# Three-pass value products and another order of loads in the first slots of a cross-attention and mixture-of-experts layer

## The chip, the cores and the metric

The kernel runs on one core of a Trainium2 chip. The metric is the device time of one execution, in microseconds; three runs of the kernel before gave 3285.74, 3287.03 and 3287.69 us, median 3287.03.

## The reference

Two residual layers are applied to x of shape (64, 128, 512): cross-attention over a context of shape (64, 128, 128), then a mixture of eight experts of which each row takes two.

```python
x = x + xattn(layernorm(x), ctx, Wq, w_kc_q, w_kc_kv, W_qr, W_kr, Wo)
x = x + ffn(layernorm(x), router_w, w1, w2, w3)

# xattn: 16 heads of 128, latent sizes 384 (queries) and 128 (context), 64 reduced
q_big = rope(einsum('bshk,hkq->bshq', (x @ Wq.T).reshape(B, S, 16, 128), w_kc_q))
kv_r  = rope(ctx)
q_r   = einsum('bshq,hqr->bhsr', q_big, W_qr)
k_r   = einsum('bld,hdr->bhlr', kv_r, W_kr)
attn  = softmax(einsum('bhsr,bhlr->bhsl', q_r, k_r))
ctx_c = einsum('bhsl,bld->bhsd', attn, kv_r)
out   = einsum('bhsd,hkd->bhsk', ctx_c, w_kc_kv) -> (B, S, 2048) @ Wo.T
```

The last two products with weights, w_kc_kv and Wo, are folded into one matrix for each head, `w_kc_kv[h].T @ Wo[:, h].T` of 128x512, called the head's value product below. It does not depend on the data rows.

## The kernel before

The 64 batch rows are 16 groups of four, and the 16 heads are eight pairs. One slot works on one pair of one group, so that there are 128 slots (`STEPS`), numbered n = 8 g + p, and three more in which the pipeline runs out; 16 further ones hold what is left of the experts. A slot is a software pipeline: for pair n it computes the queries (`query`, one for each side, that is for each head of the pair) and expands them to 384 (`expand`), for pair n-1 the reduced keys and queries (`keys`, `reduced_queries`), for pair n-2 scores, softmax, transposed probabilities and mixed context, and for pair n-3 the product with the value matrix (`out_product`, four of them, b = 0 to 3), which is added to `acc`.

Nearly every product is made in three passes: each operand is split in a high part, rounded to fp32r, and a low part, the rest, and `three_passes` (L1268 to L1270) issues high x high, high x low and low x high. The weights are split in slots -1 to 7. ScalarE (ACT) writes the high part of wq (`split_hi` 0 and 1, for the two sides) and kcq (`split_hi` 2 and 3), GpSimd (POOL) the low part (`split_lo`, L648), and SyncE (SP) stores both to DRAM (`store_wq`, `store_kcq`) from where later groups load them. `split_hi` waits for the DMA of the raw weight. The value products are different: `v_product` (L1291) is one fp32 matmul with raw inputs `kc_kv_raw` and `wo_raw` into the bank `ps_rows`; ACT and VectorE (DVE) split its result (`v_hi` L743, `v_lo` L1102) into `v_ring`. `value_pair` places pairs 0 and 1 in slots 0 and 1, and pairs 2 to 7 in slots 4 to 9, two products in a slot. Side 1 uses the same bank as side 0 and so waits for `v_lo` of side 0.

The order on each engine is written out by hand: each engine has its own `slot(t)`, and its instructions run in that order, each waiting for counters of other engines. What stands behind a waiting instruction on its engine waits too. This holds for ACT, where `exponentials`, `take_q`, the `split_hi` calls and `take_k_r` share a queue, and for SP, which issues every load and store of the attention in order: a store that waits for `split_lo` holds up the loads behind it. Fragments that matter:

```python
# ACT, slot: take_q(t,0); split_hi(p,3); exponentials(t,0); take_q(t,1);
#            split_hi(next,0); exponentials(t,1); v_hi(t,0); take_k_r(t); ...
# DVE, slot: ... row_stats; rest_of_q(t,0); ... rope_halves(n-1,1); inverses(t,0);
#            rest_of_q(t,1); add_out(t,2); inverses(t,1); rope_whole(n,0); v_lo(t,0)
# SP, end of slot 1: load_kcq; qr_w[:, 2:H]; acc, two halves; then slot 2: x_rows; wq, wq
```

`rest_of_q` is L1107, `rope_whole`, `rope_last` and `rope_halves` are L1149 to L1164, `exponentials` L832. Before slot 0 the first context is rotated on POOL (`rotate_context(0)`, L636 to L642). Slot 2 is one of two slots in which `reduced_queries` stands ahead of the transposed probabilities.

## Time and profile before

| | |
|---|---|
| median of three runs | 3287.03 us (3285.74 to 3287.69) |
| the profiled execution's own time | 3288.68 us |
| its span, first to last instruction | 3286.9 us |
| TensorE matmul busy | 3255.6 us, 99% of the span |
| VectorE, GpSimd, ScalarE busy | 2488.6, 1846.5, 1266.4 us |
| mean granted TensorE clock | 0.997 of full speed |
| slots 0, 1, 2 and 3 begin at | 13.55, 28.06, 52.49 and 83.29 us |
| slots 4 to 9 begin at | 106.01, 130.39, 154.37, 178.35, 202.33, 226.31 us |

A slot begins where the first matmul of `query(t, 0)` does. Busy shares are of the whole span; the change touches only its first 250 us, so what matters there are the stretches by slot, in which the sum of idle time, and the granted clock (1.00 is 2.4 GHz, 0.50 is 1.2 GHz), can be read. A matmul's duration in the rows is its time in the pipeline; what it costs is the distance from its start to the next one's.

### The profile page before, as it was taken

The page shows a single profiled execution, that of the slowest core. Times are in us where ns is not written, and L with a number is a line of the kernel's source. Part 1 is how long each engine was busy: PE and PEld are TensorE (multiplying, and loading weights), DVE is VectorE, ACT ScalarE, POOL GpSimd, SP SyncE. Part 2 cuts the span into 40 slices and gives each one's busy share as a digit, 9 for nine tenths or more (in the row PEclk, how much of TensorE's full clock was granted, in tenths as well). Part 3 has the DMA queues.
Part 4 walks back from the last instruction along what each step waited for, and adds up shares of the span by engine and source line. Part 5 has one row for each costly group of instructions (what it writes and reads, how often), then busy time and mean ns, then how long its engine had stood idle before and what let it go on. Part 6 is the DMA issues. An engine that isn't in the chain of part 4 may idle for free.

```text
span 3286.9 us, 47021 instructions
## 1 busy us (share of the span) xinstructions
PE 3255.6 (99%) x17050; PEld 2364.1 (72%) x17050; DVE 2488.6 (76%) x4460; ACT 1266.4 (39%) x3590; POOL 1846.5 (56%) x1548
## 2 busy tenths in 40 slices
PE   6999999999999999999999999999999999999999
PEld 4777777777777777777777777777777777774444
DVE  5777878787877878787878778787878787764443
ACT  3443433434343434334343434343343434342322
POOL 5765646474655556464746555564647465435444
PEclk8999999999999999999999999999999999999999
DMA  6556554545445454545454454545454544537664
GB/s 230 206 195 211 163 197 139 184 155 188 157 159 186 150 180 148 198 139 184 155 190 156 158 187 149 181 148 197 141 184 154 190 157 129 174 146 294 231 224 160
DMA packets 182407, 581.47 MB, mean 177 GB/s; under 512 B 18849, under 2 KB 33313, under 8 KB 161441
## 3 DMA queue, kind: packets, MB, share of 16 engines
q1 hardware_dynamic: 179872, 575.30, 51.1%
q0 software_dynamic: 2304, 3.15, 0.7%
q8 instruction: 138, 2.26, 0.3%
q14 instruction: 93, 0.75, 0.1%
HBM read 516.19 MB, written 68.48 MB: 178 GB/s over the span
## 4 chain that ended last, share of the span: by engine, by line
PE 96%; POOL 1%; DVE 1%; DMA 1%; issue 0%; ACT 0%; SPq 0%; POOLq 0%
PE ps_q L1361 11%; PE ps_q L1268 8%; PE ps_q L1269 8%; PE ps_q L1270 8%; PE ps_out L1268 7%; PE ps_out L1270 7%; PE ps_out L1269 7%; PE ps_big L1268 5%; PE ps_big L1269 5%; PE ps_big L1270 5%; PE ps_big L1506 5%; PE ps_s L1378 4%; PE ps_s L1385 3%; PE ps_s L1268 2%; PE ps_s L1520 2%; PE ps_s L1270 2%
## 5 line engine op out<-in xcount | busy, mean ns | idle before, releaser
L653 POOL TENSOR_TENSOR rot<-rot,turned 128x512 f32<-128x512 f32 x768 | 980.8, 1291 | 1131.3 <-DVE turned L1164 966.9
L1128 DVE TENSOR_TENSOR acc<-ps_out,acc 128x512 f32<-128x512 f32 x507 | 350.5, 691 | 154.8 <-PE ps_out L1270 142.0
L832 ACT ACTIVATE probs<-ps_s,neg_max 128x128 f32<-128x128 f32 x1024 | 361.5, 371 | 175.0 <-DVE neg_max L1132 175.0
L827 ACT ACTIVATE q_hi<-ps_q 128x512 fp32r<-128x512 f32 x253 | 151.6, 599 | 714.6 <-PE ps_q L1270 714.6
L1268 PE MATMUL ps_out<-v_ring,ctx_hi 128*128 128x512 f32 x1014 | 408.1, 402 | 0.4 <-DVE acc L1128 0.4
L1270 PE MATMUL ps_out<-v_ring,ctx_lo 128*128 128x512 f32 x1014 | 396.3, 391 | 0.0
L1268 PE MATMUL ps_q<-xt_hi,wq_ring 128*128 128x512 f32 x1012 | 395.0, 390 | 0.9 <-ACT xt_hi L747 0.9
L1269 PE MATMUL ps_out<-v_ring,ctx_hi 128*128 128x512 f32 x1014 | 395.8, 390 | 0.0
L1269 PE MATMUL ps_q<-xt_lo,wq_ring 128*128 128x512 f32 x1012 | 393.9, 389 | 0.0
L1270 PE MATMUL ps_q<-xt_hi,wq_ring 128*128 128x512 f32 x1012 | 393.8, 389 | 0.0
L1361 PE MATMUL ps_q<-rot,qr_w 128*64 128x512 f32 x1536 | 360.0, 604 | 11.2 <-issue 10.3
L1107 DVE TENSOR_TENSOR q_lo<-ps_q,q_hi 128x512 fp32r<-128x512 f32 x253 | 174.8, 691 | 237.7 <-ACT q_hi L827 237.7
L664 POOL TENSOR_TENSOR probs<-probs,inv_sum 128x512 f32<-128x512 f32 x256 | 266.5, 1041 | 87.3 <-DVE inv_sum L1137 87.0
L1268 PE MATMUL ps_big<-q_hi,kcq_ring 128*128 128x512 f32 x768 | 301.8, 393 | 9.1 <-DVE q_lo L1107 4.5
L1269 PE MATMUL ps_big<-q_lo,kcq_ring 128*128 128x512 f32 x768 | 301.0, 392 | 0.0
L1270 PE MATMUL ps_big<-q_hi,kcq_ring 128*128 128x512 f32 x768 | 299.5, 390 | 0.0
L1118 DVE TENSOR_TENSOR ctx_lo<-ps_s,ctx_hi 128x512 fp32r<-128x512 f32 x256 | 168.8, 688 | 143.0 <-ACT ctx_hi L855 139.6
L626 POOL TENSOR_TENSOR hidden<-gated,wide 128x512 bf16<-128x512 f32 x128 | 162.7, 1272 | 168.7 <-DVE gated L1086 165.0
L1361 PEld LDWEIGHTS ps_q<-rot,qr_w 128*64 128x64 f32 x1536 | 99.8, 137 | 184.1 <-issue 184.1
L1268 PEld LDWEIGHTS ps_out<-v_ring,ctx_hi 128*128 128x128 f32 x1014 | 190.5, 188 | 54.7 <-issue 11.7
L1268 PEld LDWEIGHTS ps_q<-xt_hi,wq_ring 128*128 128x128 f32 x1012 | 190.0, 188 | 41.8 <-ACT xt_hi L747 1.1
L1270 PEld LDWEIGHTS ps_out<-v_ring,ctx_lo 128*128 128x128 f32 x1014 | 190.3, 188 | 40.9
(175 smaller groups left out, 6614.3 us busy)
## 6 DMA issues: line engine op xcount, KB each, us to landing
wq_ring<-wq_split SPq DMA_DIRECT2D x240, 512.0 KB, 3.3
v_ring<-v_split SPq DMA_DIRECT2D x120, 1024.0 KB, 4.8
kcq_ring<-kcq_split SPq DMA_DIRECT2D x240, 384.0 KB, 3.0
wide<-weight_rows SPq DMA_DIRECT2D x16, 2048.0 KB, 9.0
acc<-x_dram SPq DMA_DIRECT2D x32, 512.0 KB, 4.0
attended<-acc SPq DMA_DIRECT2D x32, 512.0 KB, 5.1
y<-attended SPq DMA_DIRECT2D x16, 1024.0 KB, 6.2
kept<-attended SPq DMA_DIRECT2D x16, 1024.0 KB, 11.3
```

The costliest lines, as they stand in the source:

```text
L626: nc.gpsimd.tensor_tensor(hidden[g % 2][:, e].rearrange("p b s -> p (b s)"), gated[:, u % 2], wide[g % 2][:, e], ALU.mult).then_inc(hidden ...
L653: nc.gpsimd.tensor_tensor(rot[:, at, j], rot[:, at, j], turned[:, j], ALU.add).then_inc(rot_sum, 1)
L664: nc.gpsimd.tensor_tensor(probs[:, side], probs[:, side], inv_sum[:, side].unsqueeze(2).broadcast_to([P, GB, P]), ALU.mult).then_inc(probs ...
L832: last = nc.scalar.activation(probs[:, side, b], ps_s[side][:, b * P:(b + 1) * P], ACT.Exp, bias=neg_max[:, side, b:b + 1], accum_out=row_ ...
L1107: nc.vector.tensor_tensor(q_lo[:, side], query_bank(t, side)[:], q_hi[:, side].bitcast(fp32), ALU.subtract).then_inc(q_lo_done, 1)
L1118: nc.vector.tensor_tensor(ctx_lo[:, rows].rearrange("p b h s -> p (b h s)"), ps_s[half][:], ctx_hi[:, rows].rearrange("p b h s -> p (b h s ...
L1128: nc.vector.tensor_tensor(acc[:, b], out_bank(t.n, b)[:], acc[:, b], ALU.add).then_inc(acc_added, 1)
L1268: nc.tensor.matmul(out, w_hi, x_hi, start=i == 0, stop=False)
L1269: nc.tensor.matmul(out, w_hi, x_lo, start=False, stop=False)
L1270: last = nc.tensor.matmul(out, w_lo, x_hi, start=False, stop=i == len(pairs) - 1)
L1361: last = nc.tensor.matmul(ps_q[side * R:(side + 1) * R, :], qr_w[:, 2 * t.pair(1) + side, j], rot[:, at, j].rearrange("p b s -> p (b s)"), ...
L1506: last = nc.tensor.matmul(ps[u % 2][:], w13_e[:, e, which, k], rows_e[g % 2][:, k], start=k == 0, stop=k == KT - 1)
```

## The change

There are two parts. The first: for pairs 2 to 7 the raw inputs of the value product are split too, by two ACT copies (`value_inputs_hi`) behind `take_q(t, 0)` and two DVE subtractions (`value_inputs_lo`) behind `rope_halves(n-1, 1)`, and the product is made with `three_passes`. The low part of kc_kv lies in the memory of its raw form. The second: in slots -1 to 3 loads, splits and the rotation stand in another order, `v_product` of slot 0's side 1 stands inside `expand`, and the first query's eight products with the high part of x run without waiting for the low part.

```diff
             def split_value_pair(self):
+                return self.value_pair() if self.n >= 4 else None
...
# SP
-                if t.p in (0, 2) and t.has_next_group() and t.n > 0:
+                if t.p in (0, 2) and t.has_next_group() and t.n > 2:
                     load_x_rows(t.g + 1, t.p // 2)
...
                 if t.n == 0:
                     sp.dma_start(qr_w[:, 0:2], qr[:, 0:2]).then_inc(qr_loaded, 16)
+                    load_x_rows(1, 0)
...
-                if t.splits(-1):
+                if t.splits(-1) and t.n > 2:
                     store_wq(t.pair(-1), 0)
...
                 load_kcq(t, 0)
+                if t.n == 0:
+                    sp.dma_start(first_kv[:, 0], kv_groups[0]).then_inc(kv_loaded, 16)
+                if t.n == 1:
+                    sp.dma_start(qr_w[:, 2:H], qr[:, 2:H]).then_inc(qr_rest_loaded, 16)
+                if t.n == 2:
+                    for half in range(2):
+                        load_acc(0, half)
+                    load_x_rows(1, 1)
+                if t.splits(-1) and t.n <= 2:
+                    store_wq(t.pair(-1), 0)
...
-                if t.p == 1 and t.has_next_group():
+                if t.p == 1 and t.has_next_group() and t.g > 0:
                     load_turned(t.g + 1)
-                if t.p == 1 and t.has_next_group():
                     load_kv(t.g + 1)
...
                 load_kcq(t, 1)
                 if t.n == 0:
-                    load_x_rows(1, 0)
                     load_v_raw(1)
-                if t.n == 1:
-                    sp.dma_start(qr_w[:, 2:H], qr[:, 2:H]).then_inc(qr_rest_loaded, 16)
-                    for half in range(2):
-                        load_acc(0, half)
+                if t.n == 2:
+                    load_kv(1)
+                if t.n == 3:
+                    load_turned(1)
...
-            sp.dma_start(first_kv[:, 0], kv_groups[0]).then_inc(kv_loaded, 16)
# POOL: rotate_context(0) goes from ahead of slot 0 to slot 1, behind split_lo(1, 3)
+                if t.n == 1:
+                    pool.wait_ge(consts_loaded, 32)
+                    rotate_context(0)
...
                 if t.runs(0):
                     add_turned_whole(t.n, 0, t.p % 2)
+                if t.n == 0:
+                    split_lo(t.pair(-1), 1)
# ACT
+            def value_inputs_hi(pair):
+                act.wait_ge(v_raw_loaded, 32 * (pair + 1))
+                act.wait_ge(v_done, 2 * pair)
+                nc.scalar.activation(kc_kv_hi[:], kc_kv_raw[:], ACT.Copy).then_inc(value_in_hi, 1)
+                nc.scalar.activation(wo_hi[:], wo_raw[:], ACT.Copy).then_inc(value_in_hi, 1)
...
                 if t.runs(0):
                     take_q(t, 0)
+                if t.split_value_pair() is not None:
+                    value_inputs_hi(t.split_value_pair())
...
+                if n == 0:
+                    v_hi(t, 1)
                 if t.splits(-1):
                     split_hi(t.pair(-1), 2)
-                if n in (0, 1):
+                if n == 1:
                     v_hi(t, 1)
# DVE
+            def value_inputs_lo(pair):
+                dve.wait_ge(value_in_hi, 2 * (pair - 2) + 2)
+                nc.vector.tensor_tensor(kc_kv_lo[:], kc_kv_raw[:], kc_kv_hi[:].bitcast(fp32), ALU.subtract).then_inc(value_in_lo, 1)
+                nc.vector.tensor_tensor(wo_lo[:], wo_raw[:], wo_hi[:].bitcast(fp32), ALU.subtract).then_inc(value_in_lo, 1)
...
                 if t.runs(1):
                     rope_halves(n - 1, 1)
+                if t.split_value_pair() is not None:
+                    value_inputs_lo(t.split_value_pair())
# in slot 0 the low part of kvt (L1221) goes from ahead of rope_last to behind v_lo(t, 1)
# PE
+                if t.split_value_pair() is not None:
+                    if side == 0:
+                        pe.wait_ge(value_in_lo, 2 * (pair - 2) + 2)
+                    three_passes(ps_rows[:], [((kc_kv_hi[:, side], kc_kv_lo[:, side]), (wo_hi[:, side], wo_lo[:, side]))]).then_inc(v_done, 1)
+                    return
...
                 for j in range(QT):
+                    if t.written_out and t.n == 0 and side == 1 and j == 2:
+                        v_product(t, 1)
```

On SP, from the second wq load of slot 0 to the wq loads of slot 2 (`wq_ring_raw` and `kcq_ring_raw` are raw weights coming in, `wq_split` and `kcq_split` the split ones going out), the rows of slot 1's end and slot 2's start stood before:

```order
L345 DMA kcq_ring_raw<-kcq_dram 128x384
L351 DMA wq_split<-wq_ring 128x1024
L355 DMA kcq_split<-kcq_ring 128x768
L410 DMA xn<-x_turned_dram 128x2048
L393 DMA kvt<-ctx_dram 128x4x128
L345 DMA kcq_ring_raw<-kcq_dram 128x384
L536 DMA qr_w<-qr_dram 128x2688
L379 DMA acc<-x_dram 128x2x512 x2
L403 DMA x_rows<-x_dram 128x2x512
L333 DMA wq_ring_raw<-wq_dram 128x512 x2
```

and now the same stretch, from slot 1's kcq load on:

```order
L352 DMA kcq_ring_raw<-kcq_dram 128x384
L526 DMA qr_w<-qr_dram 128x2688
L358 DMA wq_split<-wq_ring 128x1024 x2
L362 DMA kcq_split<-kcq_ring 128x768
L352 DMA kcq_ring_raw<-kcq_dram 128x384
L340 DMA wq_ring_raw<-wq_dram 128x512 x2
L362 DMA kcq_split<-kcq_ring 128x768
L352 DMA kcq_ring_raw<-kcq_dram 128x384
L386 DMA acc<-x_dram 128x2x512 x2
L410 DMA x_rows<-x_dram 128x2x512
L358 DMA wq_split<-wq_ring 128x1024 x2
```

The turned x of 1 MB, the context, both halves of `acc` and the next x rows no longer stand ahead of slot 2's wq loads; `acc` and the x rows follow in slot 2. At the end of slot 3 it is now as follows, where `kc_kv_lo_raw` and `wo_raw` are the inputs of pair 2's value products:

```order
L372 DMA v_split<-v_ring 128x2048
L352 DMA kcq_ring_raw<-kcq_dram 128x384
L417 DMA xn<-x_turned_dram 128x2048
L367 DMA kc_kv_lo_raw<-kc_kv_dram 128x2x128
L368 DMA wo_raw<-wo_dram 128x2x512
L405 DMA kvt<-ctx_turned_dram 128x1024
L340 DMA wq_ring_raw<-wq_dram 128x512 x2
```

The turned x stands one place ahead of those inputs, where before nothing stood between the kcq load and them. On ACT, slot 4 began before with

```order
L827 ACTIVATE q_hi<-ps_q 128x512
L735 ACTIVATE kcq_ring<-kcq_ring_raw 128x384
L832 ACTIVATE probs,row_sum<-ps_s,neg_max 128x128 x4
L827 ACTIVATE q_hi<-ps_q 128x512
L735 ACTIVATE wq_ring<-wq_ring_raw 128x512
L832 ACTIVATE probs,row_sum<-ps_s,neg_max 128x128 x4
L743 ACTIVATE v_ring<-ps_rows 128x512
```

and begins now with

```order
L852 ACTIVATE q_hi<-ps_q 128x512
L759 ACTIVATE kc_kv_hi<-kc_kv_lo_raw 128x256
L760 ACTIVATE wo_hi<-wo_raw 128x1024
L754 ACTIVATE kcq_ring<-kcq_ring_raw 128x384
L857 ACTIVATE probs,row_sum<-ps_s,neg_max 128x128 x4
L852 ACTIVATE q_hi<-ps_q 128x512
L754 ACTIVATE wq_ring<-wq_ring_raw 128x512
```

The two copies, which wait for the raw inputs' DMA, stand ahead of the kcq split and of all exponentials of the slot.

On POOL two wq subtractions of slot 0 come earlier and the rotation (four instructions) later, as the diff shows.

## Rows read from the trace of the kernel before

**Rows 1.** The page: busy time, share and instructions; the chain by engine.

```profile
PE 3255.6 (99%) x17050; PEld 2364.1 (72%) x17050; DVE 2488.6 (76%) x4460; ACT 1266.4 (39%) x3590; POOL 1846.5 (56%) x1548
...
PE 96%; POOL 1%; DVE 1%; DMA 1%; issue 0%; ACT 0%; SPq 0%; POOLq 0%
```

**Rows 2.** Stretches by slot (1 to 5, 10): length, engines' busy, clock, DMA, GB/s.

```profile
28.03:52.49 24.46, 18.49 (x64) 11.70 (x62) 12.68 (x20) 5.87 (x11) 16.95 (x15) 0.86 0.55 191
52.49:83.29 30.80, 19.67 (x96) 12.99 (x95) 14.14 (x24) 9.77 (x29) 13.28 (x11) 0.83 0.62 227
83.29:106.01 22.72, 22.32 (x119) 16.91 (x118) 20.26 (x39) 10.02 (x30) 14.29 (x13) 1.00 0.49 168
106.01:130.39 24.38, 24.23 (x122) 17.59 (x121) 18.70 (x33) 10.54 (x30) 20.06 (x20) 1.00 0.59 208
130.39:154.37 23.98, 23.98 (x122) 17.56 (x121) 16.36 (x28) 11.93 (x30) 18.15 (x17) 1.00 0.62 217
...
250.29:272.55 22.26, 22.26 (x119) 16.94 (x118) 17.64 (x31) 8.11 (x25) 10.74 (x10) 1.00 0.82 242
```

**Rows 3.** TensorE's waits up to 280 us: line, releaser, total, times, longest.

```profile
PE ps_q L1361 <- issue: 10.3, 2, 9.5
PE ps_big L1268 <- DVE q_lo L1107: 4.5, 1, 4.5
PE ps_big L1268 <- DVE turned L1164: 3.6, 2, 2.0
```

**Rows 4.** Timeline of ACT in slot 2: start, duration, instruction, idle before.

```profile
60.97 0.53 ACT L735 ACTIVATE kcq_ring<-kcq_ring_raw 128x384 fp32r<-128x384 f32 x1 [4.54 <-DMA kcq_ring_raw<-kcq_dram]
...
69.47 0.63 ACT L735 ACTIVATE wq_ring<-wq_ring_raw 128x512 fp32r<-128x512 f32 x1 [6.09 <-DMA wq_ring_raw<-wq_dram]
```

**Rows 5.** SP's queue: the first of seven issues ahead of slot 2's wq, and wq.

```profile
52.87 0.46 SPq L410 DMA_DIRECT2D xn<-x_turned_dram  x1
...
57.48 2.73 SPq L333 DMA_DIRECT2D wq_ring_raw<-wq_dram  x2
```

**Rows 6.** Timeline of DVE in slot 1, the row ahead of the low part of q.

```profile
38.29 0.69 DVE L950 BATCH_NORM_STATS2 stats<-x_rows 128x6 f32<-128x512 f32 x1 [2.97 <-DMA x_rows<-x_dram]
```

**Rows 7.** Stretches behind the two long waits: columns as in rows 2.

```profile
39.63:46.00 6.37, 6.37 (x14) 4.33 (x14) 5.59 (x9) 1.05 (x2) 4.35 (x4) 0.52 0.41 159
72.08:78.00 5.92, 5.92 (x21) 2.40 (x22) 3.20 (x6) 1.88 (x4) 4.94 (x4) 0.63 0.36 123
```

**Rows 8.** Timeline of PE in slot 4: three passes, then the value product.

```profile
118.21 0.39 PE L1268 MATMUL ps_big<-q_hi,kcq_ring 128*128 128x512 f32 x1
...
118.89 1.02 PE L1291 MATMUL ps_rows<-wo_raw,kc_kv_raw 128*128 128x512 f32 x2
```

**Rows 9.** Issues of `wo_raw` in slots 4 and 5 (SP's timeline), and its landing times.

```profile
110.07 1.31 SPq L361 DMA_DIRECT2D wo_raw<-wo_dram  x1
...
133.36 1.27 SPq L361 DMA_DIRECT2D wo_raw<-wo_dram  x1
...
DMA to landing us min/median/max: 4.4/5.5/6.5
```

**Rows 10.** Timeline of ACT in slots 4 and 5: waits for kcq and the value product.

```profile
114.23 0.53 ACT L735 ACTIVATE kcq_ring<-kcq_ring_raw 128x384 fp32r<-128x384 f32 x1 [4.70 <-DMA kcq_ring_raw<-kcq_dram]
...
137.25 0.53 ACT L735 ACTIVATE kcq_ring<-kcq_ring_raw 128x384 fp32r<-128x384 f32 x1 [3.34 <-DMA kcq_ring_raw<-kcq_dram]
...
144.33 0.60 ACT L743 ACTIVATE v_ring<-ps_rows 128x512 fp32r<-128x512 f32 x1 [1.74 <-PE ps_rows L1291]
```

**Rows 11.** Timeline of DVE in slot 4: low part of side 0's value product.

```profile
122.28 0.68 DVE L1102 TENSOR_TENSOR v_ring<-ps_rows,v_ring 128x512 fp32r<-128x512 f32 x1
```

**Rows 12.** Groups up to 300 us: the nearest copies and subtractions.

```profile
L938 ACT ACTIVATE kr_hi<-kr_lo_raw 128x1024 fp32r<-128x1024 f32 x1 | 1.1, 1060 | 0.3 <-DMA kr_lo_raw<-kr_dram 0.3
...
L1225 DVE TENSOR_TENSOR kv_lo<-kv_next,kv_hi 128x512 fp32r<-128x512 f32 x2 | 1.4, 682 | 0.0
```

**Rows 13.** The tile kvt_lo up to 400 us: nanoseconds, minimum/median/maximum, starts.

```profile
L1221 DVE TENSOR_TENSOR kvt_lo<-kvt,kvt_hi x3: 681/682/1192, 23.5 to 399.4; 128x512 fp32r<-128x512 f32 x3
```

More of the change, by code:

```diff
@@ L696, in slot @@
                     add_turned_halves(t.n, 0, t.p % 2)
+                if t.splits(-1) and t.n > 0:
+                    split_lo(t.pair(-1), 1)
                 if t.splits(-1):
-                    split_lo(t.pair(-1), 1)
                     split_lo(t.pair(-1), 2)
@@ L1120, in rest_of_ctx, with rest_of_kvt @@
                                         ALU.subtract).then_inc(ctx_lo_done, 1)
+            def rest_of_kvt(t):
+                dve.wait_ge(kvt_hi_done, t.g + 1)
+                nc.vector.tensor_tensor(kvt_lo[:], kvt[:, 0].rearrange("p b l -> p (b l)"), kvt_hi[:].bitcast(fp32),
+                                        ALU.subtract).then_inc(kvt_lo_done, 1)
+            def value_inputs_lo(pair):
+                dve.wait_ge(value_in_hi, 2 * (pair - 2) + 2)
+                nc.vector.tensor_tensor(kc_kv_lo[:], kc_kv_raw[:], kc_kv_hi[:].bitcast(fp32), ALU.subtract).then_inc(value_in_lo, 1)
+                nc.vector.tensor_tensor(wo_lo[:], wo_raw[:], wo_hi[:].bitcast(fp32), ALU.subtract).then_inc(value_in_lo, 1)
             def add_out(t, b):
@@ L1218, in slot @@
                 add_out(t, 3)
-                if p == 0 and t.has_group():
-                    dve.wait_ge(kvt_hi_done, t.g + 1)
-                    nc.vector.tensor_tensor(kvt_lo[:], kvt[:, 0].rearrange("p b l -> p (b l)"), kvt_hi[:].bitcast(fp32),
-                                            ALU.subtract).then_inc(kvt_lo_done, 1)
+                if p == 0 and t.has_group() and n > 0:
+                    rest_of_kvt(t)
                 if p == 2 and t.has_group():
@@ L1237, in slot @@
                     v_lo(t, 1)
+                if n == 0:
+                    rest_of_kvt(t)
                 if t.runs(2):
@@ L1312, in query @@
                 tile = [slice(k * K, (k + 1) * K) for k in range(KT)]
+                if t.written_out and t.n == 0 and side == 0:
+                    out = query_bank(t, side)[:]
+                    for k in range(KT):
+                        columns = xt_hi[:, 0, k].rearrange("p b s -> p (b s)")
+                        nc.tensor.matmul(out, wq_ring[:, side, 0, tile[k]], columns, start=k == 0, stop=False)
+                        nc.tensor.matmul(out, wq_ring[:, side, 1, tile[k]], columns, start=False, stop=False)
+                    pe.wait_ge(xt_lo_done, GB)
+                    for k in range(KT):
+                        last = nc.tensor.matmul(out, wq_ring[:, side, 0, tile[k]], xt_lo[:, 0, k].rearrange("p b s -> p (b s)"),
+                                                start=False, stop=k == KT - 1)
+                    last.then_inc(q_done, 1)
+                    return
                 last = three_passes(query_bank(t, side)[:], [((wq_ring[:, side, 0, tile[k]], wq_ring[:, side, 1, tile[k]]),
@@ L1576, in slot @@
                 expand(t, 1)
-                if n in (0, 1):
+                if n == 1:
                     v_product(t, 1)
```

13 lines of the change are left out of this document (7 added, 6 removed).

## The prediction

> **What bounds the kernel now.** I read the page first. TensorE is busy 99% of the span and holds 96% of the chain [rows 1], so a change gains only by removing TensorE work, its idle time or its time at a low clock, and costs only where it makes TensorE wait. The whole change lies in the first 250 us, where the share of the span says nothing; the second view is therefore the table of stretches by slot [rows 2]. From slot 4 on TensorE is busy in all of a slot. Slot 1 is 24.46 us long with 18.49 busy at clock 0.86, slot 2 30.80 with 19.67 at 0.83. Slots with value products take 23.98 (slot 4: 24.38), slot 10 without them 22.26. Third, the list of waits names the idle time: 9.5 us ahead of the reduced queries in slot 2 (shown as "issue"), 4.5 us for the low part of q in slot 1, and 2.0 and 1.6 us for `rope_halves` in slots 0 and 2, which one row sums to 3.6 [rows 3].
>
> Why 9.5 us: the reduced queries need `k_r`, whose copy stands on ACT behind a wq split and the second exponentials. That split waited 6.09 us more for its DMA, until 69.47 [rows 4], which SP issued at 57.48 behind seven transfers of 4.35 MB by their shapes, issued from 52.87 on [rows 5]. The 4.5 us in slot 1 are the same on DVE: the row statistics ahead of the low part of q waited for x rows until 38.29 [rows 6]. Each wait was followed by a stretch at a lower clock: 6.37 us at a mean of 0.52 and 5.92 at 0.63 [rows 7]. Half speed is 1.2 GHz; work lost is 6.37 x 0.48 = 3.1 and 5.92 x 0.37 = 2.2 us.
>
> **The change, slots -1 to 3.** All TensorE costs below are distances between starts. A product of three passes takes 118.89 - 118.21 = 0.68 us [rows 8], a value product (23.98 - 22.26) / 2 = 0.86 [rows 2].
>
> Slot 0. The first query starts when the high part of x and wq are there, some 0.8 us earlier than now. In `expand` of side 1 the last product waits for `rope_halves`; the low part of kvt, 1.19 us in this place [rows 13], now stands behind it on DVE, and 0.86 us of TensorE's wait are filled by the value product. DVE's chain from the earlier start less 1.19 puts that product at 25.15 instead of 26.80, and the value product behind it is gone from there: slot 1 begins at 25.8, against 28.03 (-2.2).
>
> Slot 1. Its work is four query and expand passes (5.44 + 4.08), two value products (1.7), keys (0.7) and reduced queries (2.7): 14.7 us. The x rows are now issued in slot 0, at about 20 us, so their wait goes. POOL no longer rotates the context ahead of the wq split, so the second query's wait goes too. What is late next: value inputs of pair 1, which SP now issues behind the kcq store at about 29.7 and which need some 5 us [rows 9]; `expand` is over at 33.3, so 1.4 us of wait. The `k_r` copy then comes behind a wq split whose load lands at about 35.5: 0.9 us. 14.7 + 2.3 + 0.1 = 17.1 against 24.46 (-7.3). In that the rotation (4.3 us on POOL) is hidden beside keys and reduced queries: the next wq subtraction ends at 40.4, and TensorE wants it at 42.9. Without that cover it would cost up to 4.3.
>
> Slot 2. Work 16.5 us. wq is issued at 47.3 with 1.1 MB ahead instead of 4.35, and lands at about 51.5. But kcq of side 1 stands first on ACT, is issued only when the store ahead has its data (46.9), and lands at about 50.5. From there split 0.5, four exponentials 1.4, q 0.6, wq split 0.5, four exponentials 1.4 and the `k_r` copy 0.6 give 55.6, while TensorE is there at 52.3: 3.3 of the 9.5 us stay. The wait of 1.6 for `rope_halves` stays as it is, since DVE's order there doesn't change. 16.5 + 3.3 + 1.7 = 21.5 against 30.80 (-9.3). I count no low clock, because waits of 2.0 and 1.6 us stood before without one [rows 3].
>
> Slot 3 keeps its 22.7 us. `acc` and the x rows are issued at about 54 and wanted after 66. The first part's sum: -2.2 - 7.3 - 9.3 = **-18.8 us**. Its bounds: if the waits of slots 1 and 2 are only half removed and one of them is followed by half speed, -18.8 + 5.6 + 3.1 = -10; if every new wait I count vanishes, -18.8 - 5.6 = -24.
>
> **The change, slots 4 to 9.** TensorE saves 12 x (0.86 - 0.68) = 2.2 us. ACT gets two copies in each slot: 1024 columns 1.06 us [rows 12] and 256 about 0.4, and with overlap 1.35 together; DVE two subtractions, twice 0.6 (682 ns, next start after 0.6) for the wide one and 0.35: 1.55 us. No row shows these sizes; 1.0 and 3.0 us (1.19 for each 512 columns) bound the DVE pair, and I take 1.55, since 682 ns is what the row for other operands in SBUF has both times [rows 12].
>
> What counts is not their length but where they wait. The ACT copies stand ahead of the kcq split and the exponentials and wait for `wo_raw`. In slot 5 it is issued at 133.36 and lands 5.5 us later [rows 9], at 138.9; now ACT stands at the kcq split until 137.25 [rows 10]. Copies until 140.3, split, exponentials, q, wq split, exponentials until 144.65, against 142.6 now: the 1.74 us of idle ahead of the value product's copy [rows 10] are used up. DVE's `rope_whole` waits for the second sums and ends 2 us later, and behind it the low part of side 0's value product ends at 147.8, for which side 1's waits: TensorE is there at 146.9. 1.0 of wait less 0.4 saved is +0.55. The same walk gives +0.4 in slot 6, and in slot 7, where two more copies of x stand on ACT, +0.65. In slots 8 and 9 no weights are split, the inputs land 1.5 to 2 us earlier in the slot, and all is hidden: -0.4 each.
>
> Slot 4 is the costly one, since the turned x of 1 MB now goes ahead of the inputs. 208 GB/s at a share of 0.59 [rows 2] is 350 GB/s at full share, so 1.05 MB is 3.0 us: `wo_raw`, issued at 110.07 [rows 9] and landed at 115.8 now, lands at 118.8. ACT's copies end at 120.2, DVE's subtractions at 121.8, when TensorE has stood at the value product since 118.9. The kcq split (now 114.23 [rows 10]) and the exponentials follow, the second ones end at 124.5, `rope_whole` at 127.1, and the low part of side 0, now begun at 122.28 [rows 11], ends at 127.8. Side 1's product starts there instead of at 123.01, and saves 0.2: +4.4 us by one chain, not by both waits added. Bounds: with the turned x hidden, +1.2; with 2 us more of DMA, +6.
>
> Sum of this part: 4.4 + 0.55 + 0.4 + 0.65 - 0.8 = **+5.2 us**. Behind slot 9 nothing changes, and a phase that is shifted as a whole changes nothing.
>
> **Total.** 3288.68 (the profiled execution's own time) - 18.8 + 5.2 = 3275.1. The median of the runs shown is 1.65 us below that execution: 3273.4 us is the forecast, with a range of its own of 3268 to 3278.
>
> **A rule weighed.** The kvt subtraction on DVE reads two operands in SBUF and took 1192 ns once, while POOL was at work, and 682 as the median [rows 13]. The Trainium skill, "SBUF — State Buffer", section "Who interferes with whom", says why: a VectorE instruction with two SBUF inputs and a GpSimd instruction that reads SBUF lock each other out, each for a whole instruction. By that rule the new subtractions, unlike those that read PSUM, meet POOL's additions.
>
> **Rivals.**
> 1. DVE's new subtractions wait for POOL each time. POOL is busy 18 to 20 of 24 us in slots 4 and 5 [rows 2]. If each of the pair waits one POOL instruction of 1.3 us, they end 2.6 later; in slots 4 to 7 that moves the low part of q and `out_product`'s sum, 1.1 us each, 4.5 in all: 3277.9. For it: the one 1192. Against it: 682 for the others. The rule above is this rival's reason; the trace agrees with it in one row.
> 2. The early waits only move on. In slots 0 to 2 the kcq and wq loads stand behind stores that wait for POOL; if they land 2 us later in each of three slots, and one wait drops the clock again (3.1 us by rows 7), 8.5 to 9 us of gain are lost: 3282.1. For it: DMA shares of 1.0 whenever several transfers stand in the queue. Against: 1.1 MB ahead is a quarter of what stood there.
> 3. The value inputs cost nothing, since SP issues them early enough or ACT catches up: +5.2 becomes -2.2, 3266. Against it: ACT's rows in slots 4 and 5 show it waiting for the kcq DMA already [rows 10].
> 4. Slower than before: the wait for the value inputs becomes the bound of slots 4 to 7. ACT stands at its copies, TensorE idles at the value product for 4.5 us, as long as the wait in slot 1, and its clock falls after it as there (3.1 us more): 7.6 in each of four slots is 30.4, less 0.8, so -18.8 + 29.6 = +10.8, 3298. It decides from 4.9 us a slot ((18.8 + 0.8) / 4) on. For it: copies, exponentials, `k_r` and q share one queue. Against it: in slot 5 the inputs land 4.4 us before TensorE wants their product.
>
> **Chances.** The forecast 0.52, rival 1 0.15, rival 2 0.15, rival 3 0.12, rival 4 0.06. 0.2% of this kernel, about what its measurement can tell from none, is 6.6 us: faster means below 3280.5. That holds for the forecast, rivals 1 and 3 and a little of rival 2: 0.82. Most of rival 2 is "same", 0.12; rival 4 gives 0.06. The range 3264 to 3283 takes in rivals 1 to 3.
>
> **What would show it.** Slots 1 to 4 begin at about 25.8, 43, 64.6 and 87. In slot 2 the wait ahead of the reduced queries is 3 us, released by the `k_r` copy, with clock 1.00 in both slots. In slot 4 TensorE waits at the value product and again for the low part of side 0, and the slot is about 28.8 us; slots 5 to 7 are 24.4 to 24.6, slots 8 and 9 23.6. Slots 10 on keep 22.26. A clock below 1.00 in slot 1 or 2 would speak for rival 2, new subtractions over 0.7 us per 512 columns for rival 1, a slot 4 below 24 us for rival 3, slots 5 to 7 over 28 us for rival 4. The forecast is wrong if the early slots gain under 14 us, or slots 4 to 9 together differ from +5.2 by more than 4.

## The result and the profile after

The changed kernel takes 3275.24 us (median of 7 executions, 3274.51 to 3277.04), the kernel before beside it 3285.96 (median of 7, 3284.77 to 3287.69): a ratio of 0.9968 with a 95% interval of 0.9956 to 0.9979. It is faster by 10.7 us. The forecast was 3273.4, and the measured median lies 1.8 us above it; the forecast counted a fall of 13.6 us from the median of three runs, 3287.03. The profiled execution's own time was to be 3275.1; it is 3274.78, with a span of 3273.0. Between the two profiled executions lie 13.9 us: 12.7 up to the start of slot 10 (250.29 before, 237.57 after) and 1.2 in the rest, which the change does not touch and the measurement does not tell from nothing. That is 3 us more than between the medians: the profiled execution of the kernel before, 3288.68 us, is slower than each of its seven runs, so the terms by slot below come from a pair that flatters the change a little.

The page of the changed kernel, in the same two views as [rows 1]:

```profile
PE 3252.1 (99%) x17062; PEld 2363.7 (72%) x17062; DVE 2501.1 (76%) x4472; ACT 1272.0 (39%) x3602; POOL 1848.5 (56%) x1548
...
PE 95%; DVE 2%; DMA 1%; POOL 1%; ACT 1%; SPq 0%; issue 0%; POOLq 0%
```

DVE and ACT have the 12 instructions each of the split, and 12.5 and 5.6 us more to do; TensorE is busy 3.5 us less. That alone doesn't say where 14 us went, so the stretches by slot are next. Columns as in [rows 2]; the rows are slots 0 to 10 of the changed kernel (the first is cut from 12.74; the first pass of slot 0 starts at 11.96):

```profile
12.74:24.89 12.15, 11.16 (x44) 7.84 (x43) 6.62 (x12) 5.14 (x8) 12.07 (x10) 1.00 1.00 337
24.89:44.60 19.71, 16.60 (x63) 10.28 (x61) 13.84 (x21) 5.49 (x10) 18.61 (x17) 0.91 0.79 275
44.60:64.46 19.86, 17.53 (x95) 12.52 (x94) 14.97 (x24) 9.71 (x29) 14.29 (x13) 1.00 0.66 218
64.46:87.19 22.73, 22.34 (x120) 16.91 (x118) 20.46 (x40) 10.01 (x30) 14.33 (x13) 1.00 0.53 181
87.19:115.32 28.13, 25.72 (x124) 18.73 (x123) 20.16 (x35) 11.57 (x32) 20.93 (x19) 0.94 0.59 215
115.32:140.01 24.69, 23.95 (x124) 17.87 (x123) 18.58 (x30) 12.51 (x31) 18.01 (x16) 1.00 0.59 203
140.01:164.72 24.71, 23.98 (x125) 17.87 (x124) 20.70 (x33) 13.48 (x37) 20.59 (x18) 1.00 0.52 181
164.72:189.87 25.15, 24.19 (x125) 17.78 (x123) 22.35 (x36) 11.38 (x32) 19.68 (x17) 1.00 0.60 217
189.87:213.54 23.67, 23.67 (x124) 17.95 (x123) 21.23 (x35) 10.56 (x29) 11.22 (x10) 1.00 0.49 167
213.54:237.57 24.03, 23.92 (x125) 17.95 (x123) 21.20 (x36) 9.93 (x28) 10.76 (x10) 1.00 0.80 268
237.57:259.83 22.26, 22.26 (x119) 16.94 (x118) 17.64 (x31) 8.10 (x25) 10.73 (x10) 1.00 0.85 249
```

Slot 1 fell from 24.46 to 19.71 and slot 2 from 30.80 to 19.86, slot 3 stayed, and slot 4 grew from 24.38 to 28.13. Slot 4 begins at 87.19 instead of 106.01: 18.8 us won. Slots 4 to 9 together take 150.38 us against 144.28: 6.1 lost. TensorE's longest waits from the start of slot 0 to 280 us, beside [rows 3] (line and releaser, us in total, times, longest):

```profile
PE ps_rows L1309 <- DVE wo_lo L1159: 2.2, 1, 2.2
PE ps_rows L1337 <- DMA wo_raw<-wo_dram: 2.0, 1, 2.0
PE ps_big L1309 <- DVE turned L1203: 1.9, 2, 1.6
PE ps_rows L1309 <- DVE v_ring L1131: 1.9, 3, 0.7
PE ps_q L1418 <- issue: 1.5, 2, 0.7
```

Of the 9.5 us ahead of the reduced queries 0.7 are left, and the 4.5 for the low part of q are gone. New are 2.0 us for pair 1's `wo_raw` in slot 1, 2.2 us for the split value inputs in slot 4, and three waits of up to 0.7 for the low part of the value product in slots 5 to 7. On ACT the kcq split in slot 2 that [rows 4] has at 60.97 after 4.54 us of waiting stands here at 50.44, and the `k_r` copy starts 4.3 us behind it:

```profile
50.44 0.53 ACT L754 ACTIVATE kcq_ring<-kcq_ring_raw 128x384 fp32r<-128x384 f32 x1 [1.88 <-DMA kcq_ring_raw<-kcq_dram]
...
54.72 0.60 ACT L870 ACTIVATE k_r<-ps_q 128x512 f32<-128x512 f32 x1
...
99.30 0.42 ACT L759 ACTIVATE kc_kv_hi<-kc_kv_lo_raw 128x256 fp32r<-128x256 f32 x1 [8.59 <-DMA wo_raw<-wo_dram]
...
123.98 0.42 ACT L759 ACTIVATE kc_kv_hi<-kc_kv_lo_raw 128x256 fp32r<-128x256 f32 x1 [5.14 <-DMA wo_raw<-wo_dram]
```

The last two rows are ACT's copies of the value inputs in slots 4 and 5: ACT stood still for 8.59 and 5.14 us ahead of them, with the kcq split and the exponentials queued behind.

One stretch of slot 1 of the changed kernel has a low clock, right behind its 2.0 us of waiting for `wo_raw`:

```profile
36.00:38.00 2.00, 2.00 (x4) 1.00 (x3) 0.35 (x1) 1.09 (x2) 1.92 (x3) 0.50 1.02 314
```

Slot 4 has another, as its mean clock of 0.94 says: 0.50 between 103 and 106 us, behind the 2.2 us of waiting for `wo_lo`. Both value products of slot 4, and between them the low part of side 0 on DVE, for which side 1's product waits:

```profile
102.40 0.47 PE L1309 MATMUL ps_rows<-wo_hi,kc_kv_hi 128*128 128x512 f32 x1 [2.17 <-DVE wo_lo L1159]
...
107.37 0.68 DVE L1131 TENSOR_TENSOR v_ring<-ps_rows,v_ring 128x512 fp32r<-128x512 f32 x1
...
108.10 0.50 PE L1309 MATMUL ps_rows<-wo_hi,kc_kv_hi 128*128 128x512 f32 x1
```

The low part is ready at 108.05 and the product starts at 108.10, 20.9 us into the slot against 17.0 before (123.01 - 106.01). TensorE shows no wait there, because its wait for `wo_lo` and the half speed behind it have made it just as late.

### The profile page after: what moved, and what is told of

Its sections match the earlier page's. It is cut to its first block, busy times and chain, and to the rows that moved or that the text cites. A ratio compares the mean times of both kernels' runs of the same rounds, so it can differ in the third digit from the quotient of the medians.

```text
span 3273.0 us, 47075 instructions
## 1 busy us (share of the span) xinstructions
PE 3252.1 (99%) x17062; PEld 2363.7 (72%) x17062; DVE 2501.1 (76%) x4472; ACT 1272.0 (39%) x3602; POOL 1848.5 (56%) x1548
## 3 DMA queue, kind: packets, MB, share of 16 engines
q8 instruction: 138, 2.26, 0.3%
## 4 chain that ended last, share of the span: by engine, by line
PE 95%; DVE 2%; DMA 1%; POOL 1%; ACT 1%; SPq 0%; issue 0%; POOLq 0%
PE ps_q L1418 10%; PE ps_q L1309 8%; PE ps_q L1310 8%; PE ps_q L1311 8%; PE ps_out L1309 7%; PE ps_out L1311 7%; PE ps_out L1310 7%; PE ps_big L1309 5%; PE ps_big L1310 5%; PE ps_big L1311 5%; PE ps_big L1563 5%; PE ps_s L1435 4%; PE ps_s L1442 3%; PE ps_s L1309 2%; PE ps_s L1577 2%; PE ps_s L1311 2%
## 5 line engine op out<-in xcount | busy, mean ns | idle before, releaser
L1309 PEld LDWEIGHTS ps_out<-v_ring,ctx_hi 128*128 128x128 f32 x1014 | 190.8, 188 | 55.1 <-issue 11.7
```

Source lines behind the costliest of these rows:

```text
L1309: nc.tensor.matmul(out, w_hi, x_hi, start=i == 0, stop=False)
```

## The experiments

The theory after the result: (a) the early gain comes from three things apart, the shorter DMA queue ahead of slot 2's weights, the order in slot 0 and the rotation's place; (b) slot 4 loses because its value inputs land behind the turned x and ACT waits for them with everything else behind it. The rivals: that the split itself costs (DVE's and ACT's work, or DVE and POOL shutting each other out), and that the turned x costs slot 4 whether or not anything is split. All kernels here compute the whole reference. Diffs are against the changed kernel unless said otherwise. The kernel before, run with each of the three groups of kernels, took 3287.26, 3287.55 and 3287.23 us.

**The new order alone.** The value products of all pairs stay fp32.

```diff
             def split_value_pair(self):
-                return self.value_pair() if self.n >= 4 else None
+                return None
```

> The changed kernel with the value products of pairs 2 to 7 as one fp32 product again, so that only the other order in slots -1 to 3 is left. Theory (the value part as changed costs about what the trace shows, 28.13 - 24.38 + 3 slots of 0.7 to 1.2, less 0.3 in slots 8 and less in 9, some 6 us in all, most of it the wait of ScalarE for the value inputs in slot 4): slots 0 to 3 as in the changed kernel, slot 4 about 24.4 to 25.5 us (the 1 MB of turned x now delays only its wq split), slots 5 to 9 at 23.98, span some 4.5 to 6 us under the changed kernel's 3273.0, that is 3267 to 3268.5. Rival (the 1 MB in front costs slot 4 the same whichever way the product is made, through the wq and kcq loads behind it): slot 4 stays at 27 to 28 us and the span gains under 2.5 us.

Measured: 3273.17 us, ratio 0.9960 [0.9945, 0.9975]. Slots 1 to 3 are 20.53, 19.82 and 22.73, but slot 4 is 28.40 with nothing split in it:

```profile
88.97:117.37 28.40, 26.10 (x122) 17.95 (x121) 18.64 (x33) 10.29 (x30) 21.41 (x21) 0.94 0.64 239
```

```profile
PE ps_rows L1337 <- DVE v_ring L1131: 1.2, 1, 1.2
PE ps_s L1442 <- POOL probs L679: 1.1, 1, 1.1
```

```profile
103.09 0.63 ACT L754 ACTIVATE wq_ring<-wq_ring_raw 128x512 fp32r<-128x512 f32 x1 [3.74 <-DMA wq_ring_raw<-wq_dram]
```

The first row is slot 4, the next two its waits on TensorE, the last ACT's timeline. The value inputs hold nobody up here. It is the weight load at the slot's start that lands late: the wq split waits 3.74 us, until 14.1 us into the slot against 11.7 before, the second exponentials come behind it, then `probs` on POOL and the low part of the value product on DVE, for which TensorE waits 1.1 and 1.2 us. A stretch of half speed follows these waits (mean clock of the slot 0.94). So the turned x costs slot 4 some 4 us without any split, 2.1 of them more idle time and the rest half speed, and part (b) of the theory is incomplete: it names one of two loads that the turned x delays. In the changed kernel the wq split of slot 4 starts at 102.83 us without waiting for its load; there the late value inputs hide the late wq. The expected 24.4 to 25.5 us for slot 4 did not come; the rival in the expectation did. Slots 5 to 9 are 23.98, as before.

**The split alone, on the order of before.** `value_inputs_hi`, `value_inputs_lo` and the three passes are put into the kernel before, with nothing else of the change.

```diff
 # against the kernel before
             def split_value_pair(self):
+                return self.value_pair() if self.n >= 4 else None
...
+                if t.split_value_pair() is not None:
+                    value_inputs_hi(t.split_value_pair())
...
+                if t.split_value_pair() is not None:
+                    value_inputs_lo(t.split_value_pair())
```

> The kernel before with only the value products in three passes of split inputs; all loads, splits and the rotation in the old order, so the turned x is loaded in slot 1. Theory (slot 4's loss of 3.7 us comes mainly from the turned x ahead of the value inputs): slot 4 about 25 to 25.6 us, slots 5 to 7 about 24.7 each, 8 and 9 23.7 to 24.0; against before +1 to +3 us, same within measurement. Rival (splitting costs as much without the turned x, because ScalarE waits for the inputs anyway): slot 4 27.5 us or more, before + 5 to 6 us. The low clock and the long waits of slots 1 and 2 stay as before in both.

Measured: 3291.25 us, ratio 1.0013 [1.0003, 1.0022]: 4 us slower. Slots 4 to 9 are 25.87, 24.71, 24.74, 25.14, 23.68 and 24.05, together 148.19 against 144.28, 3.9 more. The split as the change places it is a loss by itself, in the slots where the forecast put it; in slot 4 it is 1.5 us, without the turned x ahead; ACT's copies start 9.9 us into the slot there, against 12.1 in the changed kernel.

**The turned x behind the value inputs**, at the end of slot 3.

```diff
-                if t.n == 3:
-                    load_turned(1)
                 if t.splits(2) and t.splits(1) and t.n >= 3:
                     load_v_raw(t.pair(1))
+                if t.n == 3:
+                    load_turned(1)
```

> The changed kernel with the one load of the turned x moved behind the value inputs at the end of slot 3. Theory: value inputs land 3 us earlier, ScalarE's copies begin at 9.1 to 9.5 us into slot 4 instead of 12.1, slot 4 takes 25 to 25.6 us without a drop of the clock, span 3270 to 3270.5. Rival (the queue is shared, what is behind is also late): the wq load for slot 4's split comes 3 us later and holds up the second exponentials as before, slot 4 stays over 27 us.

Measured: 3274.01 us, ratio 0.9962 [0.9947, 0.9977]. Slot 4 is 26.88: 1.25 less than in the changed kernel, 1.0 more than 25.87. That is neither the expected 25 to 25.6 nor the rival's 27. The value inputs come as early as without the turned x, but not early enough for ACT: it waits for them until 9.9 us into the slot, and then 0.8 us for the wq load, ahead of which the turned x still stands:

```profile
96.89 0.42 ACT L759 ACTIVATE kc_kv_hi<-kc_kv_lo_raw 128x256 fp32r<-128x256 f32 x1 [6.41 <-DMA wo_raw<-wo_dram]
...
101.36 0.63 ACT L754 ACTIVATE wq_ring<-wq_ring_raw 128x512 fp32r<-128x512 f32 x1 [0.81 <-DMA wq_ring_raw<-wq_dram]
```

TensorE is idle for 2.26 us of this slot, nearly the 2.41 of the changed kernel, but in smaller waits (1.2, 0.7 and 0.4) and at full clock. The other difference lies in slot 1, 17.45 us instead of 19.71. TensorE waits 1.8 us for `wo_raw` where it waits 2.0 in the changed kernel, and the clock does not fall:

```profile
26.70:44.20 17.50, 14.93 (x61) 9.62 (x60) 12.63 (x21) 5.44 (x10) 16.40 (x16) 1.00 0.85 297
...
36.00:38.00 2.00, 1.55 (x5) 0.60 (x4) 1.66 (x3) 1.59 (x3) 1.92 (x4) 1.00 1.10 339
```

Nothing that is issued up to the end of slot 1 differs between the two kernels. So the length of this wait and the clock behind it differ from one execution to another; the two profiles stand for the two outcomes, 2.2 us apart.

**The value inputs of pairs 2 to 7 in the middle of the slot**, so that `wo_raw` of pair 2 is issued at 82.29 us, 17 us into slot 3, and not at 92.53, in slot 4; the turned x stays.

```diff
-                if t.splits(2) and t.splits(1) and t.n >= 3:
-                    load_v_raw(t.pair(1))
...
                 if t.splits(-1) and t.n <= 2:
                     store_wq(t.pair(-1), 0)
+                if t.splits(2) and t.splits(1) and t.n >= 3:
+                    load_v_raw(t.pair(1))
```

> The changed kernel with the loads of the value inputs of pairs 2 to 7 issued in mid-slot, as soon as the bank's last product is made (some 17 us into the slot, behind the kcq load), not at its end. Theory (what costs in slots 4 to 7 is where the copies wait, not their 1.4 us on ScalarE and 1.6 to 2.3 us on VectorE): the copies wait for nothing, slots 5 to 9 take 23.6 us each, slot 4 24 to 25 us, span about 3264.5 to 3266, the fastest of all. Rival (the length of the copies and of the subtractions, which share a port with GpSimd, costs): slots 5 to 7 keep 24.3 us or more though no copy waits for a DMA, span over 3268.

Measured: 3269.64 us, ratio 0.9949 [0.9932, 0.9966]. Slots 4 to 9: 24.94, 23.66, 24.32, 23.66, 23.67, 23.95, together 144.20, the same as before the change, with the turned x still there. The split costs nothing where its inputs are early: slot 5 is 24.69 in the changed kernel and 23.66 here, slot 7 25.15 and 23.66. The span is 3267.8 us and not the expected 3264.5 to 3266: slots 6 and 9 take 24.32 and 23.95 us where some 23.6 were expected, and slot 0 starts 1.3 us later than in the profile of the changed kernel.

**The turned x in the middle of slot 3**, with the value products fp32, with them split, and with their inputs moved too. The three kernels ran together. The common edit:

```diff
                 if t.splits(-1) and t.n <= 2:
                     store_wq(t.pair(-1), 0)
+                if t.n == 3:
+                    load_turned(1)
...
-                if t.n == 3:
-                    load_turned(1)
```

With `split_value_pair` returning None:

> The new order of the first slots alone (value products as one fp32 product), and the turned x loaded in the middle of slot 3, where the DMA engines are idle, not at its end. Theory from the last runs (slot 4's loss belongs to the turned x that stands ahead of slot 4's wq load, not to the value split): slot 4 falls from 28.40 to 24.0 to 24.4 us with clock 1.00, slots 5 to 9 stay 23.98. Rival (the loss is from the shift of slots 0 to 3 as such, which brings slot 4's loads closer to others): slot 4 stays above 26 us.

With the split as in the change:

> The changed kernel with the turned x in the middle of slot 3. Theory: what the value split itself costs is then left, as on the old order of loads: slot 4 about 25.9, slots 5 and 6 24.7, slot 7 25.1, slots 8 and 9 23.7 and 24.05; slots 4 to 9 together 148.3 us against 144.3 with the fp32 product, so that the value part costs 4.0 us. Rival (it costs nothing once the turned x is away): 144.5 or less.

With the split, and its inputs moved as in the kernel above:

> The changed kernel with the turned x and the value inputs both loaded in the middle of the slot. Theory: copies and the wq load both come in time, slot 4 23.7 to 24.0, slots 5, 7, 8 23.66, 6 and 9 24.0 to 24.3; slots 4 to 9 together 142.5 to 143, which is 1.5 us less than with the fp32 product; time 3268 to 3269. Rival (the first part's slots 1 and 2 vary by more than this from run to run): the time is no better than the 3269.64 of the run with early inputs alone, while the sum of slots 4 to 9 is.

Measured: 3269.32 us, 0.9944 [0.9930, 0.9959]; 3273.23, 0.9958 [0.9941, 0.9974]; 3269.06, 0.9944 [0.9929, 0.9959]. Slot 4 of the first, of the second, and slots 4 and 5 of the third:

```profile
87.37:111.80 24.43, 24.23 (x123) 17.57 (x122) 18.69 (x33) 10.53 (x30) 20.07 (x20) 1.00 0.59 207
```

```profile
87.15:112.99 25.84, 24.27 (x124) 17.80 (x123) 20.64 (x35) 11.44 (x32) 20.89 (x19) 1.00 0.55 194
```

```profile
89.10:112.86 23.76, 23.76 (x125) 17.96 (x124) 19.95 (x33) 11.89 (x32) 21.22 (x19) 1.00 0.64 227
112.86:136.52 23.66, 23.66 (x124) 17.93 (x123) 19.55 (x31) 12.45 (x31) 19.19 (x16) 1.00 0.62 217
```

Read with the kernels above, slots 4 to 9 sort themselves into a table (sums, us):

| | turned x at the end of slot 3 | in its middle |
|---|---|---|
| fp32 products | 148.30 | 144.22 |
| split, inputs at the slot's end | 150.38 | 148.11 |
| split, inputs in its middle | 144.20 | 143.04 |

The turned x costs 4.1 us under fp32 products, 2.3 under split ones and 1.2 where the inputs are early: its wait and that for the inputs lie partly over one another. The last of these also has a shorter queue, since the inputs no longer stand between the turned x and wq. The split costs 3.9 where it waits for its inputs and brings 1.2 where it doesn't. Of this 1.2, 0.7 is in slot 4, which has 24.43 us with fp32 products against 23.96 in slot 5; how much of it belongs to the inputs' new place and not to the three passes is not shown, as no run has fp32 products with the inputs in mid-slot. The last of the three kernels has the lowest median of all, 18.5 us below the kernel before that ran with it, against 10.7 for the changed kernel; but it stands 0.3 us from the one without any split, so that the split's own gain can't be told from nothing in the kernel's time. In its profile slot 1 takes 21.35 us at a mean clock of 0.84, against 17.01 at 1.00 in the profile without the split: the clock in slot 1 moves more than the split does.

**Slot 2's queue back.** The rest of qr, both halves of `acc` and the next x rows are issued at the end of slot 1 again, ahead of slot 2's wq; the turned x and the context stay away.

```diff
# SP, end of slot 1
+                if t.n == 1:
+                    sp.dma_start(qr_w[:, 2:H], qr[:, 2:H]).then_inc(qr_rest_loaded, 16)
+                    for half in range(2):
+                        load_acc(0, half)
+                    load_x_rows(1, 1)
```

> The changed kernel with the rest of qr_w, both halves of acc and the second x rows loaded at the end of slot 1 again, ahead of slot 2's wq; the turned x and the context stay in their new places. Theory (slot 2's wait is the wq split on ScalarE behind 4.35 MB of loads, of which these are 2.9 MB): slot 2 waits 5 to 6 us ahead of the reduced queries, its clock falls below 1.00, and it takes 26 to 29 us against 19.9 to 21.8. Rival (the wait came from the turned x and the context alone): slot 2 stays below 23 us.

Measured: 3284.07 us, ratio 0.9990 [0.9981, 1.0000]. Slot 2 is 29.06 instead of 19.86, with

```profile
PE ps_q L1417 <- issue: 8.8, 2, 8.0
```

of which the 8.0 are ahead of the reduced queries, nearly the 9.5 of [rows 3] and more than the 5 to 6 that were expected. Against the kernel before it is 3.5 us faster, the changed kernel 10.7: this part of the queue is worth some 7 us.

**Slot 0's order back.** `v_product`, its copy and the low part of kvt of slot 0 stand where they stood before.

```diff
-                if n == 0:
-                    v_hi(t, 1)
...
-                if n == 0:
-                    rest_of_kvt(t)
...
-                    if t.written_out and t.n == 0 and side == 1 and j == 2:
-                        v_product(t, 1)
```

> The changed kernel with slot 0 as it was: value product of side 1 behind expand, its copy behind the kcq split, the low part of kvt ahead of rope_last. Loads, wq splits and rotation stay in their new places. Theory (this part was worth 1.2 us for kvt and about 0.5 for the value product inside the wait): slot 0 is 14.2 to 15 us long instead of 12.9 to 13.3, the rest unchanged but for slot 1's clock, time 3275.5 to 3278. Rival (the next wait takes the place: slot 1 waits for DMA landings anyway): slot 0 longer, slot 1 shorter by the same.

**The rotation back** ahead of slot 0 on POOL, and the first context load with it.

```diff
-                if t.n == 1:
-                    pool.wait_ge(consts_loaded, 32)
-                    rotate_context(0)
# POOL, ahead of slot 0
+            pool.wait_ge(consts_loaded, 32)
+            rotate_context(0)
```

> The changed kernel with the context rotation on GpSimd ahead of slot 0 again, its load in the first batch. Theory (the rotation's 4.3 us are hidden beside keys and reduced queries in slot 1, while ahead of slot 0 they hold up both wq subtractions): TensorE waits 2 to 4 us for the wq subtraction at slot 1's first or second query, slots 0 and 1 together are 2 to 4 us longer, time 3277 to 3280. Rival (the move bought nothing, since slot 1 waits for its value inputs anyway): same sum of slots 0 and 1 within 1 us.

**The changed kernel once more**, beside these two.

> The changed kernel itself once more, on the same chip as the others. Theory: a median of 3274 to 3276; slots 4 to 9 together 150.4 us within 0.3, while slot 1 may be 17 or near 20 us long, with the clock at 1.00 or below it. Rival: slot 1 is always near 19.7 and the short slot 1 of other runs came from their edits.

Measured, in this order: 3279.99 us, 0.9977 [0.9968, 0.9986]; 3280.74, 0.9980 [0.9971, 0.9989]; 3276.27, 0.9967 [0.9955, 0.9979] (3275.16 to 3279.18 from one execution to another). Undoing either edit loses 3.7 and 4.5 us. The intervals of the ratios overlap, but the executions hardly do: 3277.46 to 3280.40 with slot 0 undone, 3279.06 to 3282.70 with the rotation back, and 3274.51 to 3279.18 in the thirteen of the changed kernel. In the profiles slots 0 to 2 take 14.99 + 16.20 + 25.18 = 56.4 and 14.53 + 24.69 + 19.86 = 59.1 us, against 12.99 + 19.08 + 19.86 = 51.9. The waits on TensorE, first with slot 0 undone, then with the rotation back:

```profile
PE ps_big L1305 <- DVE turned L1201: 4.3, 3, 2.5
```

```profile
PE ps_rows L1335 <- DMA wo_raw<-wo_dram: 4.1, 2, 3.7
PE ps_out L1307 <- POOL wq_ring L662: 1.2, 1, 1.2
PE ps_q L1307 <- POOL wq_ring L662: 0.9, 1, 0.9
```

Slot 0's order gives 2.06 us in slot 0 (14.99 against 12.93 in the profile of the change, counted from the first pass with the high part). The rest of its loss is not in slot 0: in that profile slot 1 has no wait for `wo_raw` and takes 16.20 us, but slot 2 waits 3.3 us ahead of the reduced queries instead of 0.7 and has a mean clock of 0.86. The rotation ahead of slot 0 makes the wq subtractions late, so the stores and, behind them in SP's queue, `wo_raw` too: 3.7 us of wait instead of 2.0. Its 7.2 us in the profile are more than the 4.5 of the medians, because the two profiled executions lie 7.3 us apart (3282.48 and 3275.16). Much of it is clock: slot 1 has a mean of 0.79 over 24.69 us, against 0.91 over 19.08.

**Pair 1's inputs early as well**, to take away slot 1's wait for `wo_raw`: the kernel with both loads moved, and

```diff
-                if t.n == 0:
-                    load_v_raw(1)
...
                 if t.splits(-1) and t.n <= 2:
                     store_wq(t.pair(-1), 0)
+                if t.n == 0:
+                    load_v_raw(1)
```

> The version with the turned x and the value inputs of pairs 2 to 7 in mid-slot, and pair 1's value inputs loaded in slot 0 right behind the first wq store, no longer behind kcq. Theory (slot 1 is either 17 us or 20 to 21 us long, and the difference is half speed that follows when TensorE waits some 2 us for pair 1's inputs after an earlier short wait): no wait for wo_raw, clock 1.00 in slot 1, slot 1 16.3 to 17.2 us, time 3265 to 3267.5. Rival (the low clock comes from the wait for the k_r copy or from elsewhere): slot 1 is 19 us or more again in the profile, time 3268 to 3270 as before.

Measured: 3270.28 us, ratio 0.9948 [0.9931, 0.9964]. The wait is gone, the clock is full where the changed kernel had 0.50, and slot 1 takes 16.10 us; but slot 2 takes 23.96:

```profile
36.00:38.00 2.00, 2.00 (x11) 0.71 (x9) 2.00 (x4) 0.24 (x1) 1.92 (x4) 1.00 1.25 359
```

```profile
PE ps_q L1418 <- issue: 3.9, 2, 3.2
```

What slot 1 gives is taken back ahead of the reduced queries: their `k_r` copy hangs on ACT and on the weight loads, which don't come earlier when TensorE does. The longer wait is followed by half speed in slot 2 (mean clock 0.93). The kernel is no faster than the one without this edit, and the expected 3265 to 3267.5 us did not come.

## Why the prediction held, and where its steps did not

**The queue ahead of slot 2's wq.** Right. 1.1 instead of 4.35 MB removed the long wait, and putting most of it back brought 8.0 us back. The chain on ACT came out to 0.2 us: the reduced queries were to start at 55.6 and start at 55.42. But the wait ahead of them was to be 3.3 and is 0.7, as TensorE came later than forecast.

**How the gain splits.** The sum of the early part is right (-18.8 forecast, -18.8 measured), its terms are not. Slots 0 to 2 were to give -2.2, -7.3 and -9.3 and gave -3.2 (slot 1 begins at 24.89, not 25.8), -4.7 and -10.9. The first term is within what executions differ by: in the second profile of the changed kernel slot 1 begins at 25.78. The step that missed is slot 1: "17.1", with 1.4 us of wait for `wo_raw` and no low clock. The wait is 2.0 us, and half speed follows: at a mean of 0.91 over 19.71 us, 1.8 us of work are lost. I had taken it from [rows 3] that waits of about 2 us leave the clock alone. The runs show both outcomes in this place, slot 1 at 17.45 with full clock and at 19.71 with it reduced. Slot 2's term then missed by the same cause with the other sign: TensorE stood at the reduced queries at 54.7 instead of 52.3, 1.7 us of that from the later start of slot 2 (44.60 against 42.9), and of a wait of 3.3 us 0.7 was left. Where slot 1 took 16.92 us (the value inputs early) slot 2 took 21.82, near the forecast's 21.5. The sum came out because `k_r` on ACT sets the end of that wait, not TensorE; that the two errors cancel follows from this chain, but the forecast did not foresee it. Rival 2 had both its signs, the clock and a wait that moves on, but in one early slot and not in three.

**Slots 4 to 9.** +5.2 forecast, +6.1 measured. Slot 4 was to be 28.8 and is 28.13. The chain that was walked is the one that the rows show: ACT waits for `wo_raw`, the exponentials and DVE come behind, and the low part of side 0 releases side 1's product, 20.9 us into the slot; the forecast had 21.8. The term for the 1 MB ahead was too large by about what is missing: 3.0 us were counted for it, and the copies start 2.2 to 2.3 us later in the slot than without it (12.1 against 9.9 with the split alone). Two things were wrong beside it. TensorE was to wait at the first product and again for the low part; it waits 2.2 us once, and half speed, which the sum had not counted, takes the second wait's place. Where the clock was full, with the turned x behind the inputs, the second wait is there, 1.2 us. And the turned x without the split was put at nothing, as its whole cost stands in the split's part of the sum. It is not harmless: 28.40 us with fp32 products, since the same 1 MB also stands ahead of the slot's wq load, which I did not walk. In the changed kernel this second delay is hidden behind the first, so the number came out without it, which was luck.

Slots 5, 6 and 7 were to lose 0.55, 0.4 and 0.65 and lost 0.71, 0.73 and 1.17: the mechanism (ACT waits for `wo_raw`, then the low part of side 0's product on DVE is late) is the one that the rows show, and its size was too small, in slot 7 by half. The likely term is the DVE pair, taken as 1.55 us. That holds in slot 4 and not in slot 5, where the rows have

```profile
101.04 1.22 DVE L1159 TENSOR_TENSOR wo_lo<-wo_raw,wo_hi 128x1024 fp32r<-128x1024 f32 x1
...
125.98 2.03 DVE L1159 TENSOR_TENSOR wo_lo<-wo_raw,wo_hi 128x1024 fp32r<-128x1024 f32 x1
```

with 0.42 and 0.67 us for the narrow one, so that the pairs take 1.57 and 2.63 us from start to end. Over six slots the wide one takes 1.21 to 2.32, with some 2.03 in slots 5 to 7. No run changes this length alone. Slot 8 gained 0.3 of the 0.4 forecast, slot 9 nothing (24.03 against 23.98).

**Rival 1** (DVE's subtractions wait for POOL) was right in what happens and wrong in what it costs: in the fastest kernel all six wide subtractions take 2.32 us, and its slot 5 is still 23.66 us, all of it busy. What costs is that they begin late. **Rival 3** (nothing lost) fell for this kernel and holds in part for the one whose inputs are loaded in mid-slot, -1.2 instead of the -2.2 that was to be had: three passes save 0.16 us a product (23.98 - 23.66, over two), not 0.18, and slots 6 and 9 stay at 24.33 and 23.96, without that saving. **Rival 4** fell; no slot from 5 to 7 is over 25.15.

## What to carry over

A large load issued one place earlier delays the loads behind it in the queue (here the value inputs by 2.2 us, and in the run without the split the wq load by 2.4): walk every load that it is put ahead of, not only the one that the change is about. Two late arrivals in one slot cost no more here than one (28.13 and 28.40 us), so undo them together before either is called harmless or guilty. And a wait that ends on another engine's chain gives back what is won ahead of it on TensorE: slots 1 and 2 here took 38.1 to 41.4 us together in the profiles of all versions that kept the short queue and the rotation's place, however they shared it.

## What the hardware showed beyond expectation

The clock. In the changed kernel a wait of 2.0 us for `wo_raw` in slot 1 is followed by half speed, 0.50 (1.2 GHz). In the profiles of the other versions with the rotation in its new place, the same wait was 2.0, 2.0 and 2.1 us with half speed behind it (the changed kernel once more, the new order alone, both loads moved), 2.0 us with full clock (slot 2's queue back), and 1.8, 0.8, 0.6, 0.4 us or nothing with full clock. So the length of the wait does not decide alone, and what else does isn't settled by these runs. It goes with the time: of the thirteen executions of the changed kernel, the eight with a mean clock of 0.999 took 3274.51 to 3275.91 us, and the five with 0.998 took 3276.26 to 3279.18.

DVE and POOL. While the wide subtraction ran at 101.04 in the changed kernel, POOL's kcq subtraction took 1.97 us, against some 1.02 elsewhere, and the other way round DVE's took up to 2.32 instead of 1.21:

```profile
101.15 1.97 POOL L663 TENSOR_TENSOR kcq_ring<-kcq_ring_raw,kcq_ring 128x384 fp32r<-128x384 f32 x1 [3.21 <-ACT kcq_ring L754]
```

The surplus, 0.95 and 1.11 us, is about one instruction of the other engine. The trace agrees with the Trainium skill, "SBUF — State Buffer", section "Who interferes with whom", by which the two lock each other out for whole instructions; 1192 ns in [rows 13] was the one sign of it ahead of the change.
